# First attention phase: the mask as a matmul pass against four contraction rows and a mask on VectorE

## The chip, the cores and the metric

One core of one Trainium2 chip runs the whole program. The metric is the device time of one execution in microseconds; the kernel before has a median of 6519.89 us over 3 runs (6507.93 to 6523.45). In the text PE is TensorE, DVE VectorE, ACT ScalarE, POOL GpSimd, SP the engine whose queue issues most DMAs.

## The reference, cut to what matters

The network takes x of 32 sequences x 512 tokens x 256 channels and applies four residual blocks: a bucketed causal attention with a feed-forward block, a mixture of experts, an attention with ALiBi, and the mixture of experts again. The change is in the first. Its attention has 16 heads of 16 channels and buckets of 64 tokens; a query sees the whole bucket before its own and, causally, its own:

```python
h = _ln(x, ln1_g, ln1_b)
qkv = h @ w_qkv + b_qkv
q, k, v = jnp.split(qkv, 3, axis=-1)
kp = jnp.concatenate([jnp.zeros_like(kb[:, :1]), kb[:, :-1]], axis=1)   # the bucket before
kc = jnp.concatenate([kp, kb], axis=2)
scores = jnp.einsum('bnihd,bnjhd->bnhij', qb, kc) * scale
mask = (j < BUCKET) | (j - BUCKET <= i)
scores = jnp.where(mask, scores, -jnp.inf)
attn = jax.nn.softmax(scores, axis=-1)
ob = jnp.einsum('bnhij,bnjhd->bnihd', attn, vc).reshape(B, T, C)
x = x + ob @ w_out + b_out
h2 = _ln(x, ln2_g, ln2_b)
m = jax.nn.gelu(h2 @ w1 + b1, approximate=False) @ w2 + b2
```

## The kernel before

The program is four phases, one after the other; `phase_local` is the first. It works through the 32 sequences in *periods*, one a sequence, and in each period five stages run for five neighbouring sequences: F (load, first norm, q and k), S (values, and the maxima of the scores for the next sequence), A (the attention proper), O (output projection, second norm, feed-forward) and C (router). Every engine has an order of its own, written out by hand: a period is 40 score steps u, then 9 steps of the feed-forward part. An engine does the work of a step in the order written, and waits for others through semaphores, so a wait holds up all that is behind it on that engine.

The keys of a sequence, with one zero bucket ahead, are 5 tiles of 128 (the last of 64); the queries that can see a tile are up to 192 (QW). Heads come in 4 groups of 4. A *slot* is one key tile of one group, 20 a period; it is two steps (e = 0, 1), each for two heads. On PE step u is `scores` (L844 on): a bf16 matmul of the mask (L852: the identity against the mask's columns, zeros or -1e30), into the same PSUM tile the real one (L854) with 96 rows of stacked q and k parts plus one row that holds minus the query's maximum against ones. The tile has keys on its partitions and 2 x 192 query columns (2 x 128 for the first key tile, 2 x 64 and 64 keys for the last). ScalarE takes exp of it into `pr` (L651), which has two buffers, one a slot. In each odd step from 3 on, PE does `products` (L868) of the slot before, so that the products of slot s stand in step 2s + 3: four small matmuls (eight records) of exp and values, summed over the key tiles in one PSUM bank, with ones beside the values for the sums. They wait for ScalarE to have drained both score tiles of the slot.

The other work is hung on the steps. PE: two maxima matmuls for the next sequence in the steps u with u mod 5 = 0 or 2 (L879), and one job of a list at certain steps (`MISC`: values at 0, 2, 3, transposes, projections y at 12 and 14, zT at 16, 17, q/k at 18, 20, 22, 25, the router's logits at 19, its counts at 27, h2T at 30 and 32, mT at 39). DVE, in this order within a step: the masked maximum over keys (L743), the bias of the values (L726), and at given steps the statistics (L138, L144: C at 0, F at 1, O at 15), the normalisations (L154: x at 8, z at 12, h2 at 24), the division by the sums (L779, L781 at 4 to 7), y's residual (L788 at 12 and 14, waits for POOL's L614), the low parts of q/k (L768), and the router in small operations (19 to 29). The feed-forward part after step 40 is on PE (L956, L889), with gelu on ScalarE and four maxima a step.

What the change touches: `scores`, `products`, the DVE order of `phase_local`, the rows of QS and KS above STACK (96), which POOL fills at start by DMA, and the constants from the host.

Of the kernel before, what the change touches and what calls it, by code (L numbers as in the profile page):

```python
# [24 lines left out]
BF16 = mybir.dt.bfloat16  # L25
# [11 lines left out]
HG = 4  # L37
# [344 lines left out]


NKT, QW = 5, 3 * BUCKET

# [7 lines left out]
def phase_local(nc, ctx, used, a, d):  # L393
# [10 lines left out]

    STEPS = 2 * NG * NKT
    MISC = [(0, ("v", 0), "S"), (1, ("mT", 1), "A"), (2, ("v", 1), "S"), (3, ("v", 2), "S"), (4, ("n", 0), "O"),
# [14 lines left out]
    def max_jobs(u):  # L421


        if u < STEPS:
            return [2 * (u // 5) + u % 5 // 2] if u % 5 in (0, 2) else []
        return [k for k in (16 + 2 * (u - STEPS), 17 + 2 * (u - STEPS)) if k < TT * NPAIR]

    def sb(name, shape, dt=F32):
        return ctx.enter_context(nc.sbuf_tensor("l_" + name, shape, dt))
# [3 lines left out]

    ident, identb = sb("ident", [P, P]), sb("identb", [P, P], BF16)
    mask_q, mask_k = sb("mask_q", [P, QW]), sb("mask_k", [P, QW], BF16)
    w = {"tri": sb("tri", [P, P], BF16), "ones": sb("ones", [P, P], BF16),
# [32 lines left out]
    S = sems(nc, used, "l", """weights zeroed zero_ready cleared consts casts x_in statsF statsO statsC rstdF rstdO rstdC t0_ready hh_ready  # L469
        hi_ready bounced0 bounced1 stacked0 stacked1 m_in0 m_in1 pv_done sums_own t0_out y_in yb_ready h2_ready x_again  # L470
        res_ready x1_out z_ready gap_ready gap_exp picks_ready idx_ready sent f_own o_own c_own poolF_own poolR_own
# [24 lines left out]
    def _(sp):  # L496
        sp.dma_start(x[:], rows(a["x"], 0)).then_inc(S["x_in"], 16)
        load_all(sp, S["weights"], loads)
        sp.wait_ge(S["zero_ready"], 1)
        sp.wait_ge(S["casts"], 32)  # L500

# [75 lines left out]
    def _(pool):  # L577
# [6 lines left out]
        for p in range(2):  # L584
            pool.dma_start(KS[p][STACK:STACK + 1, :, :], a["c_one"]).then_inc(S["casts"], 16)
        chain_f = Chain(S["poolF_own"], pool, 5, S["pool_passed"])
# [106 lines left out]
    def _(dve):  # L693
# [14 lines left out]
        dve.wait_ge(S["weights"], LOADED)  # L708
        V.tensor_copy(identb[:], ident[:])
        V.tensor_copy(mask_q[:], masks[:, 0, :])  # L710
        V.tensor_copy(mask_k[:], masks[:, 1, :])
        V.tensor_copy(w["tri"][:], trif)
# [5 lines left out]
        def add_bias(i, p, q):  # L718
# [9 lines left out]
            ins.then_inc(free[k], 1)  # L728

        def period(i, p, on_now):  # L730
            n = i + 2
            for u in range(STEPS + FT + 1):
                for k in max_jobs(u) if "S" in on_now else ():
                    if k == 0 and "A" in on_now:
                        dve.wait_ge(full[JM.bank(("mT", 0))], JM.turn(n - 1, ("mT", 0)))
                    if k == 16 and "A" in on_now:
                        dve.wait_ge(full[JM.bank(("mT", 1))], JM.turn(n, ("mT", 1)))
                    at, hp, t = JS.bank(("s", k)), k // TT, k % TT
                    dve.wait_ge(full[at], JS.turn(i + 1, ("s", k)))
                    apart(dve, S["dve_passed"])  # L740
                    for e in range(2):
                        of_head = bank[at][:, e * QW:(e + 1) * QW]
                        ins = V.tensor_tensor_reduce(of_head, of_head, mask_q[:], 1.0, -3e38, ALU.add, ALU.max,  # L743
                                                     nm[:, t, 2 * hp + e:2 * hp + e + 1])
                    ins.then_inc(free[at], 1)
# [86 lines left out]
    def _(pe):  # L832
# [11 lines left out]
        def scores(i, p, u):  # L844

            g, kt, e = u // (2 * NKT), u // 2 % NKT, u % 2
            hp, (q0, q1, m0) = 2 * g + e, queries_of(kt)
            nk, nq = min(P, KPAD - kt * P), q1 - q0
            pe.wait_ge(free[e], JA.turn(i, ("st", u)))
            apart(pe, S["pe_passed"])  # L850
            to = bank[e][0:nk, 0:2 * nq].rearrange("p (h q) -> p h q", h=2)
            M.matmul(to, identb[0:nk, 0:nk], mask_k[0:nk, m0:m0 + nq].unsqueeze(1).broadcast_to([nk, 2, nq]),  # L852
                     start=True, stop=False)
            M.matmul(to, KS[p][0:STACK + 1, hp, kt * P:kt * P + nk], QS[p][0:STACK + 1, 2 * hp:2 * hp + 2, q0:q1],  # L854
                     start=False, stop=True).then_inc(full[e], 1)

        def products(i, p, slot):
# [4 lines left out]
            if kt == 0:  # L862
                pe.wait_ge(free[4], JO.turn(i, ("o", g)))
            for e in range(2):
                pe.wait_ge(free[e], JA.drained(i, ("st", 2 * slot + e)))
            apart(pe, S["pe_passed"])
# [880 lines left out]
def shape_constants():  # L1747
# [11 lines left out]
    qb, qi = b, j  # L1759
    mask_k = np.where((qb == kb + 1) | ((qb == kb) & (kj <= qi)), f(0), none)  # L1760
    c = {"c_ident": np.eye(P, dtype=f), "c_masks": np.stack([mask_q, mask_k], 1).astype(f)}
    c["c_tri"] = (q[:, None] <= q[None, :]).astype(f)
# [5 lines left out]
    c["c_spare"] = np.broadcast_to((NB * T + 1 + q[:, None]).astype(f), (P, TT)).copy()  # L1768
    c["c_one"] = np.ones((1, NPAIR, KPAD), f)

# [49 lines left out]
```

## Time and profile before

| | |
|---|---|
| median of 3 runs | 6519.89 us |
| the profiled execution | 6501.97 us, its span 6500.2 us |
| granted TensorE clock over the span | 0.933 |
| PE, DVE, ACT, POOL busy | 90%, 58%, 43%, 28% |
| first phase | 0 to about 2870 us |
| L852, mask matmuls | 1280, mean 304 ns |
| L854, score matmuls | 1280, mean 417 ns |

Busy time is the union of an engine's instructions. A matmul's record overlaps the next one's, so what a matmul costs PE is the distance between starts, not its duration. The granted clock is the share of 2.4 GHz: 1.00 is 2.4 GHz, 0.50 is 1.2 GHz.

### The profile page before, as it was taken

To read this page: it belongs to the slowest core of one execution; us is meant where nothing else is said; L and a number is where in the kernel's file an instruction comes from. 1 tells how busy PE (TensorE), PEld (TensorE's weight loads), DVE (VectorE), ACT (ScalarE), POOL (GpSimd) and SP (SyncE) were. 2 spreads that over 40 slices of the span, in tenths; PEclk is the share of its full clock that TensorE was granted. 3 is DMA by queue.
4 is the path that set the end of the run, shared out by engine and by line. 5 is a ranking of instruction groups with operands and counts; after the bars stand their busy time and mean duration, and the time that the engine had idled before them with its cause. 6 is when DMAs were issued, how large, how long until landed. Compare 5 with 4: busy or idle time off the path is not lost. (4 is left out here: it accounts for less than half of the span.)

```text
span 6500.2 us, 116260 instructions
## 1 busy us (share of the span) xinstructions
PE 5881.0 (90%) x34564; PEld 3569.5 (55%) x34564; DVE 3737.7 (58%) x12379; ACT 2808.1 (43%) x5409; POOL 1791.3 (28%) x1622
## 2 busy tenths in 40 slices
PE   4999999999999999987976999999999999999699
PEld 2566666666666666656962344444444344443598
DVE  4555555555555555534434777676766676675354
ACT  1333344433333443332322555555555555555233
POOL 1122222222222222223541222232222222322354
PEclk7999999999999999998987989898989999998799
DMA  8544455545444554404764555555554444442255
GB/s 208 110 101 103 104 109 112 106 103 101 93 93 90 96 99 94 71 21 111 157 117 85 102 101 102 99 103 101 102 98 94 87 86 86 86 89 47 66 109 90
DMA packets 480360, 638.10 MB, mean 98 GB/s; under 512 B 59939, under 2 KB 301881, under 8 KB 479772
## 3 DMA queue, kind: packets, MB, share of 16 engines
q1 hardware_dynamic: 418048, 562.36, 42.8%
q0 software_dynamic: 61760, 68.44, 6.1%
q8 instruction: 339, 5.55, 0.4%
q14 instruction: 213, 1.74, 0.1%
HBM read 342.11 MB, written 320.34 MB: 102 GB/s over the span
## 5 line engine op out<-in xcount | busy, mean ns | idle before, releaser
L1544 DVE TENSOR_REDUCE b_nm<-b_bank 128x1 f32<-128x512 f32 x2048 | 1299.5, 683 | 586.6 <-PE b_bank L1692 580.8
L1473 ACT ACTIVATE b_pr<-b_bank 128x512 f32<-128x512 f32 x2048 | 1112.9, 596 | 529.7 <-PE b_bank L1683 510.9
L743 DVE CUSTOM_DVE_ANT_0 l_bank<-l_bank,l_mask_q 128x192 f32<-128x192 f32 x2048 | 681.7, 386 | 804.8 <-PE l_bank L879 732.2
L1683 PE MATMUL b_bank<-b_QS,b_KS 53*128 53x512 f32 x2048 | 861.1, 503 | 137.2 <-ACT b_pr L1473 99.1
L1692 PE MATMUL b_bank<-b_KS,b_QS 52*128 52x512 f32 x2048 | 880.8, 497 | 95.9 <-DVE b_nm L1544 74.4
L651 ACT ACTIVATE l_pr<-l_bank 128x384 f32<-128x384 f32 (+2 forms) x1280 | 530.6, 425 | 639.1 <-PE l_bank L854 629.6
L1683 PEld LDWEIGHTS b_bank<-b_QS,b_KS 53*128 53x128 f32 x2048 | 342.7, 200 | 704.7 <-issue 373.4
L1619 PE MATMUL b_bank<-b_pr,b_VP 128*32 128x512 f32 x4096 | 623.1, 684 | 0.4
L854 PE MATMUL l_bank<-l_QS,l_KS 97*128 97x384 f32 (+2 forms) x1280 | 525.5, 417 | 0.0
L956 PE MATMUL l_bank<-l_nT,l_w 128*128 128x512 f32 x1024 | 493.4, 604 | 28.9 <-ACT l_mT L639 22.2
L639 ACT ACTIVATE l_parts<-l_bank,l_bf 128x512 f32<-128x512 f32 x256 | 175.9, 687 | 702.4 <-PE l_bank L956 702.4
L889 PE MATMUL l_bank<-l_w,l_parts 128*128 128x256 f32 x2048 | 478.6, 379 | 0.0
L889 PEld LDWEIGHTS l_bank<-l_w,l_parts 128*128 128x128 f32 x2048 | 389.1, 190 | 148.5 <-issue 107.1
L879 PE MATMUL l_bank<-l_KS,l_QS 96*128 96x192 f32 x2048 | 424.1, 309 | 45.0 <-DVE l_nm L743 22.0
L1692 PEld LDWEIGHTS b_bank<-b_KS,b_QS 52*128 52x128 f32 x2048 | 360.1, 198 | 188.5 <-DVE b_nm L1544 156.2
L852 PE MATMUL l_bank<-l_mask_k,l_identb 128*128 128x384 bf16 (+2 forms) x1280 | 389.4, 304 | 56.2 <-ACT l_pr L651 21.6
L287 POOL DMA_INDIRECT d_queue<-b_z,b_idx x256 | 253.3, 989 | 556.8 <-DVE b_idx L251 482.8
L879 PEld LDWEIGHTS l_bank<-l_KS,l_QS 96*128 96x128 f32 x2048 | 322.8, 196 | 146.0 <-issue 81.6
L1246 PE MATMUL e__bank<-e_w2p,e_h 128*128 128x256 f32 x3072 | 384.4, 285 | 0.7 <-DVE e_h L1188 0.7
L1232 PE MATMUL e__bank<-e_xT,e_w1p 128*128 128x512 f32 x1536 | 365.6, 394 | 11.8 <-DVE e_xT L1177 11.8
L1246 PEld LDWEIGHTS e__bank<-e_w2p,e_h 128*128 128x128 f32 x3072 | 372.7, 192 | 1.2 <-DVE e_h L1188 1.1
L1232 PEld LDWEIGHTS e__bank<-e_xT,e_w1p 128*128 128x128 f32 x1536 | 287.8, 190 | 70.2 <-issue 12.5
(229 smaller groups left out, 8941.9 us busy)
## 6 DMA issues: line engine op xcount, KB each, us to landing
l_QS<-d_q_parts SPq DMA_DIRECT2D x384, 128.0 KB, 7.2
l_KS<-d_k_parts SPq DMA_DIRECT2D x384, 128.0 KB, 7.8
b_QS<-d_q_parts SPq DMA_DIRECT2D x384, 128.0 KB, 6.7
b_KS<-d_k_parts SPq DMA_DIRECT2D x384, 128.0 KB, 7.2
e_x<-d_queue SPq DMA_DIRECT2D x64, 520.0 KB, 4.7
d_q_parts<-l_parts SPq DMA_DIRECT2D x64, 512.0 KB, 2.7
d_k_parts<-l_parts SPq DMA_DIRECT2D x64, 512.0 KB, 2.7
d_q_parts<-b_parts SPq DMA_DIRECT2D x64, 512.0 KB, 2.8
```

Of the source, the lines that this page charges most:

```text
L651: A.activation(pr[0:nk, slot % 2, 2 * e:2 * e + 2, 0:nq], bank[e][0:nk, 0:2 * nq].rearrange("p (h q) -> p h q", h=2), ACT.Exp).then_inc(fr ...
L743: ins = V.tensor_tensor_reduce(of_head, of_head, mask_q[:], 1.0, -3e38, ALU.add, ALU.max, nm[:, t, 2 * hp + e:2 * hp + e + 1])
L854: M.matmul(to, KS[p][0:STACK + 1, hp, kt * P:kt * P + nk], QS[p][0:STACK + 1, 2 * hp:2 * hp + 2, q0:q1], start=False, stop=True).then_inc( ...
L879: ins = M.matmul(bank[at][:, e * QW:(e + 1) * QW], QS[p][0:STACK, 2 * hp + e, t * P:(t + 1) * P], KS[p][0:STACK, hp, t * P:t * P + QW], st ...
L889: ins = M.matmul(bank[5 + q][:, t % 2 * C:(t % 2 + 1) * C], G[m % 4][:, t * P:(t + 1) * P], w2[:, m, :], start=m == 0 and t % 2 == 0, stop ...
L1232: ins = M.matmul(bank[k][:], w1[at][:, wp, c, m * P:(m + 1) * P], xT[:, xp, c, :], start=(c, wp, xp) == parts[0], stop=(c, wp, xp) == part ...
L1246: ins = M.matmul(bank[k][:, t % 2 * C:(t % 2 + 1) * C], h[:, hp, m, t * P:(t + 1) * P], w2[at][:, wp, m, :], start=(m, hp, wp) == parts[0] ...
L1473: A.activation(pr[:, slot % 2, 2 * (u % 2) + s, :], bank[k][:], ACT.Exp).then_inc(free[k], 1)
L1544: V.tensor_reduce(nm[:, k % TT, to:to + 1], bank[at][:], AX.X, ALU.max, negate=True).then_inc(free[at], 1)
L1619: ins = M.matmul(outputs[32 * s:32 * s + 32, :], VP[p][:, kt, HG * g + s, :], pr[:, slot % 2, s, :], start=kt == 0, stop=kt == TT - 1)
L1683: M.matmul(bank[k][:], of_parity(KS[p], s, ROWS + 1)[:, hp, kt * P:(kt + 1) * P], of_parity(QS[p], s, ROWS + 1)[:, hp, :], start=True, sto ...
L1692: M.matmul(bank[at][:], of_parity(QS[p], e, ROWS)[:, hp, t * P:(t + 1) * P], of_parity(KS[p], e, ROWS)[:, hp, :], start=True, stop=True).t ...
```

## The change

The mask is split in two. Which 64-query block sees which 64-key block goes into four more contraction rows: a key carries a one in the row of its block number modulo 4, and a query carries 0 in the two rows of the blocks that it sees and -2^100 in the others, so exp gives zero there. The causal triangle is applied after exp: DVE multiplies the columns of the own bucket by 0 or 1 (after a minimum with 3e38) in place in `pr`, one operation a slot for its four heads, 256 or 512 elements a partition. `products` waits for this and no longer for ScalarE. The mask matmul L852 and the tiles `identb` and `mask_k` are gone.

```diff
+    ROWS = STACK + 1 + CLASSES
...
-    ident, identb = sb("ident", [P, P]), sb("identb", [P, P], BF16)
-    mask_q, mask_k = sb("mask_q", [P, QW]), sb("mask_k", [P, QW], BF16)
+    ident = sb("ident", [P, P])
+    mask_q, causal = sb("mask_q", [P, QW]), sb("causal", [P, P])
...
-            pool.dma_start(KS[p][STACK:STACK + 1, :, :], a["c_one"]).then_inc(S["casts"], 16)
+            pool.dma_start(KS[p][STACK:ROWS, :, :], a["c_class_k"]).then_inc(S["casts"], 16)
+            pool.dma_start(QS[p][STACK + 1:ROWS, :, :], a["c_class_q"]).then_inc(S["casts"], 16)
...
+        def cut_causal(i, slot):
+
+            q0, q1, m0 = queries_of(slot % NKT)
+            nk, nq = min(P, KPAD - slot % NKT * P), min(q1 - q0, P - m0)
+            for e in range(2):
+                dve.wait_ge(free[e], JA.drained(i, ("st", 2 * slot + e)))
+                apart(dve, S["dve_passed"])
+            V.scalar_tensor_tensor(pr[0:nk, slot % 2, :, 0:nq], pr[0:nk, slot % 2, :, 0:nq], 3e38,
+                                   causal[0:nk, m0:m0 + nq].unsqueeze(1).broadcast_to([nk, HG, nq]),
+                                   ALU.min, ALU.mult).then_inc(S["pr_masked"], 1)
+
         def period(i, p, on_now):
             n = i + 2
             for u in range(STEPS + FT + 1):
+                if "A" in on_now and u % 2 == 0 and 0 < u <= STEPS:
+                    cut_causal(i, u // 2 - 1)
...
-            M.matmul(to, identb[0:nk, 0:nk], mask_k[0:nk, m0:m0 + nq].unsqueeze(1).broadcast_to([nk, 2, nq]),
-                     start=True, stop=False)
-            M.matmul(to, KS[p][0:STACK + 1, hp, kt * P:kt * P + nk], QS[p][0:STACK + 1, 2 * hp:2 * hp + 2, q0:q1],
-                     start=False, stop=True).then_inc(full[e], 1)
+            M.matmul(to, KS[p][0:ROWS, hp, kt * P:kt * P + nk], QS[p][0:ROWS, 2 * hp:2 * hp + 2, q0:q1],
+                     start=True, stop=True).then_inc(full[e], 1)
...
-            for e in range(2):
-                pe.wait_ge(free[e], JA.drained(i, ("st", 2 * slot + e)))
+            pe.wait_ge(S["pr_masked"], NG * NKT * i + slot + 1)
```

## Rows read from the trace of the kernel before

**Rows 1.** Sums by stretch: start:end, busy us of each engine (instructions), PEclk, DMA share, GB/s.

```profile
1000.00:2000.00 1000.00, 965.34 (x6243) 641.53 (x6242) 553.33 (x2611) 398.69 (x805) 240.97 (x244) 0.99 0.50 102
1414.03:1466.30 52.27, 50.27 (x399) 33.12 (x397) 36.25 (x162) 25.15 (x57) 16.34 (x17) 1.00 0.66 137
1466.30:1501.50 35.20, 32.70 (x144) 22.27 (x141) 12.35 (x66) 9.13 (x12) 4.10 (x5) 1.00 0.26 55
```

**Rows 2.** Groups by line and form, 1000 to 2500 us: count | busy us, mean ns | idle before.

```profile
L852 PE MATMUL l_bank<-l_mask_k,l_identb 128*128 128x384 bf16 x420 | 138.5, 330 | 11.1 <-ACT l_pr L651 11.1
```

**Rows 3.** PE in order of time: start, us, line, tiles, form, count [idle before].

```profile
1420.95 0.34 PE L852 MATMUL l_bank<-l_mask_k,l_identb 128*128 128x384 bf16 x1
...
1421.30 0.60 PE L934 MATMUL l_bank<-l_ident,l_oT 128*128 128x128 f32 x4
...
1425.89 0.24 PE L852 MATMUL l_bank<-l_mask_k,l_identb 64*64 64x128 bf16 x1
1426.06 0.27 PE L854 MATMUL l_bank<-l_QS,l_KS 97*64 97x128 f32 x1
...
1429.62 1.91 PE L944 MATMUL l_bank<-l_wo,l_nT 128*128 128x256 f32 x8
1431.38 0.33 PE L852 MATMUL l_bank<-l_mask_k,l_identb 128*128 128x384 bf16 x1
```

**Rows 4.** DVE groups by form, 1000 to 2500 us, and four statistics in order of time.

```profile
L768 DVE SCALAR_TENSOR_TENSOR l_parts<-l_bank,l_bqk,l_parts 128x512 fp32r<-128x512 f32 x72 | 54.1, 751 | 58.6 <-ACT l_parts L673 58.6
...
1417.17 1.39 DVE L138 BATCH_NORM_STATS2 l_stC<-l_res 128x6 f32<-128x256 f32 x4
```

**Rows 5.** DVE in order of time, same period.

```profile
1420.52 0.38 DVE L144 BATCH_NORM_AGGREGATE l_mvF<-l_stF 128x2 f32<-128x6 f32 x4
...
1436.13 0.69 DVE L788 TENSOR_TENSOR l_y<-l_bank,l_y 128x512 f32<-128x512 f32 x1 [5.33 <-POOL l_y L614]
1436.96 1.39 DVE L154 TENSOR_SCALAR l_z<-l_res,l_mvC,l_rsC 128x256 f32<-128x256 f32 x4
...
1460.54 0.16 DVE L251 TENSOR_TENSOR l_idx<-l_s,l_r 128x8 uint32<-128x8 f32 x1
```

**Rows 6.** PE in order of time: products, and PE's wait for y.

```profile
1419.58 0.43 PE L868 MATMUL l_bank<-l_pr,l_VP 128*32 128x128 f32 x8
...
1426.63 0.53 PE L868 MATMUL l_bank<-l_pr,l_VP 128*32 128x192 f32 x8
...
1435.15 0.53 PE L868 MATMUL l_bank<-l_pr,l_VP 128*32 128x192 f32 x8
...
1436.97 0.63 PE L162 MATMUL l_bank<-l_ident,l_rows 128*128 128x128 f32 x4 [0.89 <-DVE l_y L788]
...
1439.33 0.53 PE L868 MATMUL l_bank<-l_pr,l_VP 128*32 128x192 f32 x8
...
1452.38 0.53 PE L868 MATMUL l_bank<-l_pr,l_VP 128*32 128x192 f32 x8
...
1455.67 0.53 PE L868 MATMUL l_bank<-l_pr,l_VP 128*32 128x192 f32 x8
...
1459.31 0.32 PE L868 MATMUL l_bank<-l_pr,l_VP 64*32 64x64 f32 x8
...
1465.91 0.53 PE L868 MATMUL l_bank<-l_pr,l_VP 128*32 128x192 f32 x8
```

**Rows 7.** Sums by stretch, as in rows 1: two places with a lower granted clock.

```profile
4050.00:4150.00 100.00, 92.18 (x474) 40.39 (x472) 68.59 (x169) 54.59 (x104) 25.27 (x25) 0.86 0.54 102
6000.00:6300.00 300.00, 243.36 (x1484) 210.44 (x1483) 122.31 (x339) 91.79 (x168) 120.88 (x87) 0.84 0.40 82
```

**Rows 8.** POOL in order of time, same period.

```profile
1423.51 1.04 POOL L611 TENSOR_TENSOR l_rsF<-l_rtF,l_half 128x4 f32<-128x4 f32 x1
...
1433.63 2.38 POOL L614 TENSOR_TENSOR l_y<-l_y,l_bo 128x1024 f32<-128x1024 f32 x1 [9.09 <-DMA l_y<-d_x]
...
1443.26 2.35 POOL L620 TENSOR_TENSOR l_res<-l_res,l_bf 128x1024 f32<-128x1024 f32 x1
```

More of the change, by code:

```diff
@@ L381 @@
 HALF_DMAS = 12
+CLASSES = 4
 NKT, QW = 5, 3 * BUCKET
@@ L469, in phase_local @@
     S = sems(nc, used, "l", """weights zeroed zero_ready cleared consts casts x_in statsF statsO statsC rstdF rstdO rstdC t0_ready hh_ready
-        hi_ready bounced0 bounced1 stacked0 stacked1 m_in0 m_in1 pv_done sums_own t0_out y_in yb_ready h2_ready x_again
+        hi_ready bounced0 bounced1 stacked0 stacked1 m_in0 m_in1 pv_done pr_masked sums_own t0_out y_in yb_ready h2_ready x_again
         res_ready x1_out z_ready gap_ready gap_exp picks_ready idx_ready sent f_own o_own c_own poolF_own poolR_own
@@ L499, in _ @@
         sp.wait_ge(S["zero_ready"], 1)
-        sp.wait_ge(S["casts"], 32)
+        sp.wait_ge(S["casts"], 64)
         def row_of_maxima(f, buf, s):
@@ L708, in _ @@
         dve.wait_ge(S["weights"], LOADED)
-        V.tensor_copy(identb[:], ident[:])
         V.tensor_copy(mask_q[:], masks[:, 0, :])
-        V.tensor_copy(mask_k[:], masks[:, 1, :])
+        V.tensor_copy(causal[:], masks[:, 1, 0:P])
         V.tensor_copy(w["tri"][:], trif)
@@ L846, in scores @@
             g, kt, e = u // (2 * NKT), u // 2 % NKT, u % 2
-            hp, (q0, q1, m0) = 2 * g + e, queries_of(kt)
+            hp, (q0, q1, _) = 2 * g + e, queries_of(kt)
             nk, nq = min(P, KPAD - kt * P), q1 - q0
@@ L1759, in shape_constants @@
     qb, qi = b, j
-    mask_k = np.where((qb == kb + 1) | ((qb == kb) & (kj <= qi)), f(0), none)
-    c = {"c_ident": np.eye(P, dtype=f), "c_masks": np.stack([mask_q, mask_k], 1).astype(f)}
+    causal = ((qb == kb + 1) | ((qb == kb) & (kj <= qi))).astype(f)
+    c = {"c_ident": np.eye(P, dtype=f), "c_masks": np.stack([mask_q, causal], 1).astype(f)}
     c["c_tri"] = (q[:, None] <= q[None, :]).astype(f)
@@ L1768, in shape_constants @@
     c["c_spare"] = np.broadcast_to((NB * T + 1 + q[:, None]).astype(f), (P, TT)).copy()
-    c["c_one"] = np.ones((1, NPAIR, KPAD), f)
+    key_of, query_of = np.arange(KPAD) // BUCKET, np.arange(T) // BUCKET + 1
+    classes = np.arange(CLASSES)
+    own = key_of[None, :] % CLASSES == classes[:, None]
+    c["c_class_k"] = np.concatenate([np.ones((1, NPAIR, KPAD), f), np.broadcast_to(own[:, None, :], (CLASSES, NPAIR, KPAD)).astype(f)])
+    seen = (query_of[None, :] - classes[:, None]) % CLASSES <= 1
+    c["c_class_q"] = np.broadcast_to(np.where(seen, f(0), f(-2.0 ** 100))[:, None, :], (CLASSES, NH, T)).copy()
     def cut(v):
```

## The prediction

> **What bounds the kernel now.** I read the sums by stretch first, then the groups by form, then one period in order of time on PE and on DVE, and last the waits. The kernel is four phases; only the first one is touched (0 to about 2870 of the span's 6500.2 us). There PE is busy 96.5% of a steady stretch at a granted clock of 0.99, DVE 55% [rows 1]. The first phase runs one sequence a period, 32 of them with attention. The period followed below begins at 1414.03 (the first score matmul) and the next at 1501.53: 87.5 us; the one after takes 86, so 86.8 on average. It has two halves. For 52.3 us the 40 score steps run, PE 50.3 busy and DVE 36.3; then for 35.2 us the feed-forward part, PE 32.7 and DVE 12.4 [rows 1]. So PE sets the time, and 55% of DVE is an average over a half where it is 69% busy and one where it has two thirds idle. The change loads the first half alone.
>
> **What is removed.** Each step of the scores is a bf16 mask matmul and the real one. The pair with 384 columns takes 0.35 us from its start to the next one's (1420.95 to 1421.30); 384 columns at 2.4 GHz are 0.16 of that, so the pass goes for 0.15 to 0.16 and 0.19 is left [rows 2, 3]. With 256 columns it gives 0.10 (256 columns by the same clock, 0.107), and in the 64-row block 0.17 (1425.89 to 1426.06, the start of its real matmul). A period has 24, 8 and 8 of these: 24 x 0.15 + 8 x 0.10 + 8 x 0.17 = 5.8 us. Over 32 periods 185 us, if nothing took the place of the passes. The four added contraction rows I cost at nothing: they add no column, and the matmuls over 128 rows keep the same pace a column (eight records of 256 columns in 1.76 us, 0.22 each, two passes of 0.107) [rows 3]. At start they bring DMAs of 2 x (92 + 131) KB; at the 137 GB/s of a busy stretch [rows 1] that is 3 us. I take 0, as the weights and fills load beside them, and keep 3 as the other end.
>
> **What is added on DVE.** 20 masks a period: 12 of 128x512 elements, 8 of 256 a partition. No row shows this form in SBUF. From below: four 128x256 operations out of SBUF take 1.39 us in all, 0.41 the first and 0.33 for each more [rows 4], so 512 elements cost 0.33 + 0.27 = 0.60 of DVE and some 0.67 until a waiting engine sees them; from above the same operation of 128x512 out of PSUM takes 0.751 [rows 4]. I take 0.65 and 0.40, the lower end, as its operands are in SBUF. Together 12 x 0.65 + 8 x 0.40 = 11.0 us. DVE's first half goes to 47 us busy: it would fit into 52, were it free to choose the order.
>
> **The order is what costs.** The mask of slot s stands on DVE at the head of step 2s+2, behind everything that DVE does in the steps up to 2s+1; PE does the products of slot s in step 2s+3, in order, and until now waited there for ScalarE alone. Behind these products on PE stand the maxima and the projections, and on many of those DVE's next step waits. So a DVE that runs late now stops PE, and a PE that stops makes DVE later. I walk the period with today's durations, times from its start; unlisted products have no stall. PE: score step 0.19 (0.15 with 256 columns), products 0.46, two maxima 0.2 to 0.3, four transposes 0.45, a group of 8 projection matmuls 1.75 (1429.62 to 1431.38) [rows 3].
> - Slot 0: PE arrives at 5.05. DVE has the statistics of two tiles first and is done at 6.87 (1420.52 + 0.38 - 1414.03) [rows 5]; masked at 7.25. Today 5.55 (1419.58) [rows 6]: 1.7 late. (There are 20 such starts; the first, the last and six between stand in the rows, the others come from the same view.)
> - Slots 1, 2, 3: DVE's bias for the values, its n rows and its maxima of the odd steps stand ahead, and come from what PE did just before. Masked at 9.9, 12.75 and 15.7, against 8.13, 10.55 and 12.60 (1426.63): 3.1 late. Slots 4 and 5 pass without a stall (17.8, 20.6: 2.8 late, as the passes are gone).
> - Slot 6: at step 12 DVE waits until 22.10 for POOL's y, which hangs on a DMA and not on PE (5.33 us of idle today), then adds (0.7) and normalises z until 24.3 [rows 5]. Masked at 24.95 against products at 21.12 today (1435.15) [rows 6]: 3.8 late. POOL's add takes 2.38 and waited 9.09 for the DMA [rows 8]. Today PE loses 0.89 a little later to the same y [rows 6]; that is inside this.
> - Slot 7: DVE has y's second half, maxima and four statistics as those of [rows 4] ahead: 29.05 against 25.30 (1439.33), 3.75 late. To slot 10 PE gains on it with three projections in a row: 40.1 against 36.85, 3.25 late.
> - Slot 11: the low part of q/k (0.75 [rows 4]), then six small routing operations (1.2): 43.3 against 38.35 (1452.38), 4.95 late. Slot 12: its mask stands behind the low part of the last q/k, which waits for the projection that PE does after the products of slot 11, and for ScalarE: 48.05 against 41.64 (1455.67), 6.4 late [rows 5, 6].
> - Slot 13 behind maxima and the first ranks: 50.8 against 43.60, 7.2 late. Slot 14 behind the rest of the ranks, 2.7 us of small operations that end at 46.66 today (1460.54 + 0.16): 53.95 against 45.28 (1459.31), 8.7 late [rows 5, 6].
> - Slots 16, 17, 18: products, maxima, DVE's maxima (0.71) and mask in a ring: 61.95 against 51.88 (1465.91), 10.1 late.
>
> Slot 19 has the long transposes and maxima for cover. From there PE runs the second half as today, as DVE is busy for 12.4 of its 35.2 us [rows 1]. The start of that half is 10.1 us late. In every other period POOL's y comes 1.3 us sooner (20.8 for 22.1 at the middle), which I let take 1.2 off those: 9.5 a period. 28 periods have all the stages: 266 us. The first two and the last two, with less on DVE, I put at 3 + 8 + 7 + 5 = 23. At a full clock the sum is +290 us, the 185 saved being already inside.
>
> **The clock.** In 52 + 10 = 62 us PE then has 47 to 48 us of work, 76% busy. The granted clock falls in this kernel where PE is broken up: 0.86 in a stretch at 92% busy in a later phase, 0.84 in one at 81%, against 1.00 in the first half today [rows 1, 7]. I take 0.87 for it, an estimate between the two. That is 26% of 62 us at 1.2 GHz, where PE does 8.1 us of full-speed work less; PE works three quarters of that time (6), and of this I let the stalls take up somewhat under half: 3.5 us a period, 100 in all. Bounds: 0 and 8 a period (0 to 225).
>
> Sum: the profiled execution took 6501.97 (span 6500.2), 18 under the median of the runs, 6519.89. 6502 + 290 + 100 = 6892; I say 6890, and leave the 18 to the range.
>
> **Two places where POOL is near.** A mask reads pr and causal from SBUF. POOL's add to res (2.35 us) starts at 29.23 [rows 8] and, as y's statistics come 0.7 later, would run to 32.2; the mask of slot 8 falls at 30.7. Its root chain for x has an operation of 1.04 us (9.48 to 10.52) [rows 8] where the mask of slot 1 falls. The page "SBUF — State Buffer" of the Trainium skill (Who interferes with whom) says that a DVE instruction with two SBUF inputs and a GpSimd instruction that reads SBUF block each other entirely, the later one waiting. No row of today has a large DVE operation of that kind, so this trace neither bears it out nor denies it. As a mechanism from rows: slot 8's mask would end at 32.2 rather than 31.4, slot 1's 1 us later: +1 to +2.5 us a period, 30 to 75 in all. It is a rival of its own, below.
>
> **Rivals.**
> - *The ring without the clock.* PE keeps 0.97 to 1.00. For it: the first half has waits of 0.89 us and keeps 1.00 today [rows 1, 6]. Against: the low rows just named. 6502 + 290 = 6790. Chance 0.24.
> - *The ring, POOL's block and a deeper fall of the clock.* 290 + 50 + 200: 7040. For it: masks fall on POOL's long operations; against: these are 3 in 87 us. Chance 0.14.
> - *Only the fixed waits count.* DVE catches up wherever it doesn't wait for POOL, for instance if the mask costs 0.4 us and not 0.65. Then 1.7 at slot 0, 3 at y, less 3.5 of passes saved after: +1 to +2 a period, 6530 to 6560, a third of that within what a measurement can tell. Against: the ring of slots 11 to 18 has no cover. Chance 0.06.
> - *Faster: PE stays the bound.* Its place is each product; it wins if the mask is done before PE arrives, that is if DVE is never more than one step behind. Then the 185 us are the gain: 6320 to 6340. It needs DVE to lag by under 0.8 us at slots 0, 6, 11 and 14, where today's rows put it at 1.3 to 3.9. Chance 0.05. That the mask pass isn't what PE gives up is ruled out by the diff: it is dropped for all 40 steps.
>
> Forecast 0.51. Range: 6690 to 7080 takes in the forecast, the ring without the clock, and most of the third; it leaves out the two low cases (0.11) and the top of the third. Slower by over 0.3% (about 20 us, what a measurement of this kernel tells from none) 0.93, within 0.02, faster 0.05.
>
> **What would show it.** Right: 20 DVE operations a period at 0.60 to 0.75 us, period 96 to 101 us, with the second half unchanged at 35; idle on PE before the products, released by DVE's mask, 12 to 16 us a period, longest at slots 0, 6, 7, 12 and 14; granted clock of the first half 0.8 to 0.93. Wrong: PE over 90% busy in the first phase, or products still released by ScalarE, or the loss spread into the second half. What breaks the number most is the clock and a mask over 0.75 us: each 0.1 on it is 1.1 us a period, 30 in all.

## The result and the profile after

The changed kernel takes 7279.5 us (7270.2 to 7293.0, 4 runs) against 6519.4: a ratio of 1.117, interval 1.115 to 1.119. It is slower, as forecast, but by 760 us and not by 390; the prediction of 6890 (range 6690 to 7080) missed. The profiled execution has a span of 7282.7 us. Of the 782.5 us more in the span, 758 are in the first phase (2941 before, 3699 after, from its first matmul to the next phase's). The third phase, whose code is the same, took 25 us more (2679, 2704). The first phase, counted to the next one's first matmul, ends at 2974 in the kernel before, and not at 2870.

Sums by stretch of the kernel after, as in [rows 1]: a steady stretch, then the two halves of one period (it begins at 1776.47).

```profile
1000.00:2000.00 1000.00, 830.89 (x4463) 544.63 (x4464) 546.16 (x2200) 305.95 (x617) 194.05 (x188) 0.81 0.41 80
1776.47:1846.46 69.99, 54.82 (x351) 36.00 (x350) 47.02 (x176) 24.63 (x55) 19.87 (x20) 0.80 0.59 113
1846.46:1886.54 40.08, 36.48 (x151) 23.89 (x150) 13.96 (x72) 9.57 (x14) 1.51 (x2) 0.88 0.11 29
```

The page's slices, PE and its clock (each digit is a tenth, over 182 us):

```profile
PE   4888888888878888888879779989999998999699
...
PEclk7787878878878788788789879888988998899799
```

The first phase is the digits up to the 21st: PE at 7 or 8 (4 in the first) and the clock at 7 or 8 in every slice, so the loss is spread evenly and not at one place.

PE's busy share fell from 96.5% to 83%, and the granted clock from 0.99 to 0.81. The second half takes 40.1 us for 35.2, at a clock of 0.88 for 1.00; but its 40.1 still hold the wait and the products of slot 18, and the 35.2 of [rows 1] begin behind them. From behind these products to the next period it is 37.6 us for 35.2, in a stretch in which the change does nothing. DVE is busy for 47.0 us of the first half, as the prediction has it; but the half is 70 us long.

PE in order of time in that period, the products that wait (start, us, ..., [idle before <- who ended it]), as in [rows 6]; L882 is the products and L741 DVE's mask:

```profile
1784.01 0.54 PE L882 MATMUL l_bank<-l_pr,l_VP 128*32 128x128 f32 x8 [2.26 <-issue]
...
1794.29 0.79 PE L882 MATMUL l_bank<-l_pr,l_VP 128*32 128x192 f32 x8 [1.69 <-DVE l_pr L741]
...
1808.20 0.87 PE L882 MATMUL l_bank<-l_pr,l_VP 128*32 128x192 f32 x8 [2.35 <-DVE l_pr L741]
...
1824.29 0.53 PE L882 MATMUL l_bank<-l_pr,l_VP 128*32 128x192 f32 x8 [1.86 <-DVE l_pr L741]
...
1830.94 0.53 PE L882 MATMUL l_bank<-l_pr,l_VP 128*32 128x192 f32 x8 [1.94 <-DVE l_pr L741]
1834.33 0.87 PE L882 MATMUL l_bank<-l_pr,l_VP 128*32 128x192 f32 x8 [1.78 <-DVE l_pr L741]
...
1848.18 0.87 PE L882 MATMUL l_bank<-l_pr,l_VP 128*32 128x192 f32 x8 [1.41 <-DVE l_pr L741]
```

These are slots 0, 3, 7, 11, 12, 13 and 18. The same matmuls of 192 columns are recorded at 0.53 us in some places and at 0.87 in others: the latter ran at 1.2 GHz. In the group of the products the new wait stands beside the count (1000 to 2000 us, PE):

```profile
L882 PE MATMUL l_bank<-l_pr,l_VP 128*32 128x192 f32 (+2 forms) x1440 | 108.0, 379 | 157.1 <-DVE l_pr L741 130.3 <-issue 26.8
```

The waits of the same stretch, after (who waits <- for whom: sum in us, count, longest):

```profile
DVE l_bank L760 <- PE l_bank L893: 294.0, 160, 4.7
...
PE l_bank L882 <- DVE l_pr L741: 130.3, 105, 3.9
```

In the same list of the kernel before stands DVE's wait, and no wait of the products:

```profile
DVE l_bank L743 <- PE l_bank L879: 254.5, 147, 2.7
```

(L893 and L879 are PE's maxima matmuls, L760 and L743 the maxima on DVE.) After the change both directions of the ring are there: PE waits 130 us for the mask, and DVE waits for PE's maxima matmuls, 33 us a period where it was 22.

**The period's budget.** Means over 25 inner periods, from the trace of each kernel. Idle is the sum of the gaps ahead of PE's instructions, and the halves are parted in both kernels at the last score step, so that the wait and the products of slot 18 count in the second:

| | period | first half | its idle | its clock | second half | its clock |
|---|---|---|---|---|---|---|
| before | 86.8 | 51.8 | 1.6 | 0.99 | 35.0 | 1.00 |
| after | 111.9 | 72.3 | 16.3 | 0.78 | 39.6 | 0.87 |

PE has 15.7 us more idle a period (14.7 and 1.0). Its work, which is the time less the idle, has lost the mask passes and yet takes 5.8 us more in the first half (50.2 to 56.0) and 3.6 more in the second (33.4 to 37.1).

### The profile page after: what moved, and what is told of

Its sections match the earlier page's. It is cut to its first block and busy times, and to the rows that moved or that the text cites. A ratio compares the mean times of both kernels' runs of the same rounds, so it can differ in the third digit from the quotient of the medians.

```text
span 7282.7 us, 115987 instructions
## 1 busy us (share of the span) xinstructions
PE 6179.0 (85%) x33284; PEld 3732.1 (51%) x33284; DVE 4155.5 (57%) x13018; ACT 2806.4 (39%) x5409; POOL 1828.8 (25%) x1624
## 3 DMA queue, kind: packets, MB, share of 16 engines
q14 instruction: 229, 1.88, 0.1%
## 5 line engine op out<-in xcount | busy, mean ns | idle before, releaser
L760 DVE CUSTOM_DVE_ANT_0 l_bank<-l_bank,l_mask_q 128x192 f32<-128x192 f32 x2048 | 685.1, 385 | 1094.3 <-PE l_bank L893 1031.9
L882 PE MATMUL l_bank<-l_pr,l_VP 128*32 128x192 f32 (+2 forms) x5120 | 384.4, 379 | 532.7 <-DVE l_pr L741 450.3
L869 PE MATMUL l_bank<-l_QS,l_KS 101*128 101x384 f32 (+2 forms) x1280 | 612.4, 508 | 34.8 <-issue 19.5
L970 PE MATMUL l_bank<-l_nT,l_w 128*128 128x512 f32 x1024 | 567.5, 682 | 15.8 <-issue 10.8
L893 PE MATMUL l_bank<-l_KS,l_QS 96*128 96x192 f32 x2048 | 501.9, 354 | 49.7 <-DVE l_nm L760 26.2
L882 PEld LDWEIGHTS l_bank<-l_pr,l_VP 128*32 128x32 f32 (+1 forms) x5120 | 127.3, 123 | 771.5 <-issue 770.9
L893 PEld LDWEIGHTS l_bank<-l_KS,l_QS 96*128 96x128 f32 x2048 | 396.8, 239 | 186.6 <-issue 117.1
L741 DVE SCALAR_TENSOR_TENSOR l_pr<-l_pr,l_causal 128x512 f32<-128x512 f32 (+2 forms) x640 | 411.8, 648 | 87.8 <-ACT l_pr L656 57.0
L869 PEld LDWEIGHTS l_bank<-l_QS,l_KS 101*128 101x128 f32 (+1 forms) x1280 | 284.9, 231 | 181.0 <-issue 172.7
```

The lines of the kernel that those rows point to most:

```text
L869: M.matmul(to, KS[p][0:ROWS, hp, kt * P:kt * P + nk], QS[p][0:ROWS, 2 * hp:2 * hp + 2, q0:q1], start=True, stop=True).then_inc(full[e], 1)
L893: ins = M.matmul(bank[at][:, e * QW:(e + 1) * QW], QS[p][0:STACK, 2 * hp + e, t * P:(t + 1) * P], KS[p][0:STACK, hp, t * P:t * P + QW], st ...
L970: ins = M.matmul(to[:], w1[:, c, k * P:(k + 1) * P], nT[:, c, :], start=c == 0, stop=c == CT - 1)
```

## The experiments

Each table entry further below is from the same measure. The first four take the change apart.

**No mask at all.** The mask pass stays dropped, DVE's operation goes too:

```diff
-                if "A" in on_now and u % 2 == 0 and 0 < u <= STEPS:
-                    cut_causal(i, u // 2 - 1)
...
-            pe.wait_ge(S["pr_masked"], NG * NKT * i + slot + 1)
+            for e in range(2):
+                pe.wait_ge(free[e], JA.drained(i, ("st", 2 * slot + e)))
```

> Leaves the causal mask out entirely: no mask pass on PE, no mask on DVE, products wait for ScalarE as in the kernel before. Theory 'ring and clock' (PE stands at the products behind a late DVE, and the broken-up PE then loses its clock): with the DVE wait gone both go. The passes give 5.8 us a period, less what the fixed wait for y takes back (some 1.5): 6340 to 6400 us, granted clock of the first phase 0.97 or more. Rival 'the passes carried the clock' (PE falls under what keeps its clock as soon as the passes are gone, whatever DVE does): clock below 0.9 here too and over 6600 us.

Measured: 6501.8 us, ratio 0.998 (0.996 to 0.999), 10 runs. Sum of the stretch, as above:

```profile
1000.00:2000.00 1000.00, 928.25 (x5782) 621.08 (x5781) 552.54 (x2629) 394.19 (x800) 234.89 (x241) 0.97 0.51 101
```

The clock is there (0.97 from 200 to 2700 us, with 0.99 before), so dropping the passes alone doesn't bring the fall to 0.81. The time lies between the two theories, 102 us over the first one's range and 98 under the rival's: the gain is 1.2 us a period and not 4.3 to 5.8. PE's work is 4.1 us shorter, and its idle 2.9 us longer (4.2 for 1.6 in the first half). The waits name a reason for the idle. DVE stands for POOL's y 5.6 us a period on average (61.4 us in 11 waits, 1000 to 2000 us) where it was 4.0 (47.5 in 12), and at the longest more than the 5.33 us of [rows 5]:

```profile
1418.00 0.69 DVE L803 TENSOR_TENSOR l_y<-l_bank,l_y 128x512 f32<-128x512 f32 x1 [7.06 <-POOL l_y L619]
```

What a pass takes is seen in PE's order of time, in both kernels from four transposes to the next products, first with the pass (the kernel before) and then without (this one):

```profile
1421.30 0.60 PE L934 MATMUL l_bank<-l_ident,l_oT 128*128 128x128 f32 x4
1421.73 0.33 PE L852 MATMUL l_bank<-l_mask_k,l_identb 128*128 128x384 bf16 x1
1421.76 0.47 PE L854 MATMUL l_bank<-l_QS,l_KS 97*128 97x384 f32 x1
1422.16 0.53 PE L868 MATMUL l_bank<-l_pr,l_VP 128*32 128x192 f32 x8
```

```profile
1401.64 0.44 PE L867 MATMUL l_bank<-l_QS,l_KS 101*128 101x384 f32 x1
1401.92 0.60 PE L947 MATMUL l_bank<-l_ident,l_oT 128*128 128x128 f32 x4
1402.28 0.42 PE L867 MATMUL l_bank<-l_QS,l_KS 101*128 101x384 f32 x1
1402.63 0.53 PE L881 MATMUL l_bank<-l_pr,l_VP 128*32 128x192 f32 x8
```

It is 0.86 us with the pass and 0.71 without, so the pass of 384 columns takes 0.15. Counted from the start of the scores alone it would be 0.08 (0.43 and 0.35): without the pass the record of the score matmul begins 0.07 sooner behind the transposes, and that is part of the gain.

**The load without the wait.** DVE does the same operations on a tile of its own:

```diff
-            V.scalar_tensor_tensor(pr[0:nk, slot % 2, :, 0:nq], pr[0:nk, slot % 2, :, 0:nq], 3e38,
+            after(dve, S["pr_masked"], NG * NKT * i + slot)
+            V.scalar_tensor_tensor(spare[0:nk, :, 0:nq], causal[0:nk, m0:m0 + nq].unsqueeze(1).broadcast_to([nk, HG, nq]), 3e38,
...
-            pe.wait_ge(S["pr_masked"], NG * NKT * i + slot + 1)
+            for e in range(2):
+                pe.wait_ge(free[e], JA.drained(i, ("st", 2 * slot + e)))
```

> DVE does the same 20 operations a period at the same places, of the same size, on a tile of its own; the products wait for ScalarE as before, so the output lacks the causal mask. 'Ring and clock': DVE's load stays, the direct wait of PE goes; PE is held only through PSUM banks that DVE drains late. 6400 to 6650 us, clock 0.93 or more. Rival 'load' (11 us more on DVE and its blocking by POOL cost by themselves, PE would wait for the banks anyway): over 7000 us, clock about 0.8 as after the change.

Measured: 6699.2 us, ratio 1.028 (1.026 to 1.031), 49 us over the range of the first theory and 300 under the rival. The load alone costs 7.0 us a period over the kernel with no mask:

```profile
1000.00:2000.00 1000.00, 912.92 (x5363) 605.60 (x5362) 640.29 (x2649) 364.41 (x739) 234.38 (x223) 0.91 0.48 95
```

DVE is busy for 640 us (546 in the change, whose periods are longer), PE at 91%, the clock at 0.91. It is not the bulk, so "load" as the whole cause falls; but of the 760 us it leaves 180.

**The wait without the load.** Order and waits of the change, 4 columns a head in the operation:

```diff
-            V.scalar_tensor_tensor(pr[0:nk, slot % 2, :, 0:nq], pr[0:nk, slot % 2, :, 0:nq], 3e38,
-                                   causal[0:nk, m0:m0 + nq].unsqueeze(1).broadcast_to([nk, HG, nq]),
+            V.scalar_tensor_tensor(pr[0:nk, slot % 2, :, 0:4], pr[0:nk, slot % 2, :, 0:4], 3e38,
+                                   causal[0:nk, m0:m0 + 4].unsqueeze(1).broadcast_to([nk, HG, 4]),
```

> All waits and the order are those of the changed kernel, but the DVE operation takes 4 columns a head (about 0.1 us and not 0.68), so most of the causal mask is left out. 'Ring and clock', with the order as the main cost: the stalls at slots 0, 6, 11, 12 and 14 stay, about 5 of the 10 us of lateness a period; 6650 to 6850 us, clock 0.85 to 0.93. Rival 'duration': without the 0.68 us nothing is late and it runs as the kernel with no mask, under 6450 us.

Measured: 7074.7 us, ratio 1.086 (1.084 to 1.089): above the range that I gave it, and far from the rival's. The place in DVE's order alone costs 19.4 us a period over the kernel with no mask, with 12.7 us of idle in the first half:

```profile
1000.00:2000.00 1000.00, 859.54 (x4716) 567.21 (x4712) 510.79 (x2331) 321.46 (x645) 192.56 (x202) 0.85 0.43 85
```

Over the same 1000 us DVE is less busy (511 us) than in the kernel with no mask (553), though per period, which is longer, it is more; and PE's clock is at 0.85 for 0.97. Taking nearly all the work out of the mask gives back 7.0 of the 25.1 us. The operation isn't tiny everywhere: 0.16 to 0.18 us in most slots, but at slot 8, where POOL's add has begun before it, it ends with the add:

```profile
1703.67 2.35 POOL L625 TENSOR_TENSOR l_res<-l_res,l_bf 128x1024 f32<-128x1024 f32 x1
...
1704.23 1.83 DVE L741 SCALAR_TENSOR_TENSOR l_pr<-l_pr,l_causal 128x16 f32<-128x16 f32 x1
```

**One slot of slack.** A third buffer for the exponentials, products two steps later; all else as in the change:

```diff
-    pr, oT = sb("pr", [P, 2, HG, QW]), sb("oT", [P, NG, T])
+    pr, oT = sb("pr", [P, 3, HG, QW]), sb("oT", [P, NG, T])
...
-                if "A" in on_now and u % 2 == 1 and 0 < u // 2 <= NG * NKT:
-                    products(i, p, u // 2 - 1)
+                if "A" in on_now and u % 2 == 1 and 1 < u // 2 <= NG * NKT + 1:
+                    products(i, p, u // 2 - 2)
```

> The changed kernel with three buffers for the exponentials instead of two, and the products one slot later (step 2s+5 in place of 2s+3; ScalarE's copies of the outputs two steps later). Computes all. Theory 'ring': two more steps of slack take PE's waits for the mask away and leave DVE's load; near the run with the load and no wait, 6650 to 6800 us, clock 0.88 to 0.93. Rival 'DVE is simply behind': over 7000 us.

Measured: 6701.8 us, ratio 1.027 (1.025 to 1.029), the same as the load with no wait. Its sum, the same stretch:

```profile
1000.00:2000.00 1000.00, 914.08 (x5272) 604.93 (x5272) 622.37 (x2601) 360.44 (x723) 234.47 (x224) 0.89 0.48 94
```

All masks are computed and applied, and 578 us are gone. So the ring between PE and DVE, and what hangs on it, is 578 of the 760 us; with this slack little is left of the direct wait:

```profile
PE l_bank L882 <- DVE l_pr L741: 29.8, 31, 2.2
```

130.3 us of waits for the mask have become 29.8. Over half of what is left is slot 12, with 1.98 us a period of 3.66: there the mask now falls on POOL's other add to res, and takes 1.88 us. What this costs was not tested.

```profile
1553.29 2.35 POOL L627 TENSOR_TENSOR l_res<-l_res,l_y 128x1024 f32<-128x1024 f32 x1 [10.63 <-DVE l_rows L154]
...
1554.31 1.88 DVE L741 SCALAR_TENSOR_TENSOR l_pr<-l_pr,l_causal 128x512 f32<-128x512 f32 x1
```

**Work put into the stalls.** In eight steps just ahead of the longest waits the score matmul is issued again and again:

```diff
+FILL = {3: 8, 9: 9, 17: 7, 25: 6, 27: 6, 29: 10, 37: 3, 39: 7}
...
+            for again in range(1 + FILL.get(u, 0)):
+                ins = M.matmul(to, KS[p][0:ROWS, hp, kt * P:kt * P + nk], QS[p][0:ROWS, 2 * hp:2 * hp + 2, q0:q1],
+                               start=True, stop=True)
+            ins.then_inc(full[e], 1)
```

> The changed kernel with PE work put into its stalls: in the score steps 3, 9, 17, 25, 27, 29, 37 and 39, just before the products that wait longest for DVE (1.0 to 2.7 us each), the score matmul is issued 3 to 10 times more with the same values, 56 a period and some 9 us at the full clock. Nothing leaves the path. Theory 'the clock is two thirds of the loss' (16 of 25 us a period, because PE is broken up): more work, less time: 6950 to 7200 us, clock of the first phase 0.86 or more. Rival 'the low clock only fills time that PE waits anyway': 7280 or more, up to 7400 where the fillers outlast the stall.

Measured: 7200.9 us (7161.8 to 7213.2), ratio 1.103 (1.101 to 1.106), just over the upper end of what I expected and clear of the rival. Sum of the same stretch as above:

```profile
1000.00:2000.00 1000.00, 882.38 (x5046) 606.40 (x5045) 564.14 (x2238) 317.75 (x630) 200.46 (x192) 0.86 0.42 83
```

1792 matmuls more than in the change, nothing taken off any path, and 79 us less time. The clock went from 0.81 to 0.86. This shows that the low clock is on the path, and that work in place of idle raises it; it does not show how much of the loss it is, as the fillers took time of their own and left 11.3 us of idle.

**Score matmuls twice.** The same in all steps, 1280 more:

```diff
+            for again in range(2):
+                ins = M.matmul(to, KS[p][0:ROWS, hp, kt * P:kt * P + nk], QS[p][0:ROWS, 2 * hp:2 * hp + 2, q0:q1],
+                               start=True, stop=True)
+            ins.then_inc(full[e], 1)
```

> The changed kernel with each score matmul issued twice (same values): PE has about as much more work as the dropped mask passes, DVE and the waits unchanged. 'Ring and clock': the second matmuls mostly stand in the stalls and hold the clock up: 7150 to 7350 us against 7280, clock of the first phase above 0.81. Rival 'the clock hangs on nothing that work in the stalls changes' with PE's work on the path: 7280 + 100 to 185 = 7380 to 7465, clock 0.81.

Measured: 7271.8 us, ratio 1.115 (1.110 to 1.119), clock 0.86 for 0.81 over the same stretch:

```profile
1000.00:2000.00 1000.00, 855.49 (x4828) 587.99 (x4829) 549.79 (x2213) 307.39 (x620) 194.17 (x189) 0.86 0.42 82
```

More work on PE costs no time here, but two things stand against each other in that: in the first half PE's work is 3.8 us longer and its idle 2.9 shorter, and in the second half the work is 1.7 us shorter, at a clock of 0.93 for 0.87. So this run does not show that PE's work is off the path.

**POOL's add.** The add of the feed-forward bias cut to 4 elements:

```diff
-                chain_r.link(V.tensor_tensor(res[:], res[:], everywhere(bf2), ALU.add))
+                chain_r.link(V.tensor_tensor(res[:, 0:1, 0:4], res[:, 0:1, 0:4], bf2[:, 0:4].unsqueeze(1), ALU.add))
```

> The changed kernel with POOL's add of the second bias to the residual (2.35 us, just ahead of slot 8's mask) cut to 4 elements, so that bias is left out of most of the output. Slot 8's mask took 2.2 us in the changed kernel and 0.69 in all other slots. Theory 'POOL's add blocks the mask': slot 8's mask at 0.69, 1.5 us a period less of DVE, 7190 to 7250 us. Rival 'it is the order of DVE's waits': slot 8 stays at 2.2 us and the time at 7280.

Measured: 7281.8 us, ratio 1.117. The first theory was right on the mask and wrong on the time. DVE and POOL of the change in order of time, at slot 8 of the period above:

```profile
1809.23 2.35 POOL L625 TENSOR_TENSOR l_res<-l_res,l_bf 128x1024 f32<-128x1024 f32 x1
...
1810.53 1.61 DVE L741 SCALAR_TENSOR_TENSOR l_pr<-l_pr,l_causal 128x512 f32<-128x512 f32 x1
```

The mask takes 1.61 us in this period, of which POOL's add covers the first 1.05.

The mask of slot 8 had a median of 2.21 us in the change, and has 0.69 here. The groups of the 512-element mask by form (1000 to 2500 us), of the change and then of this kernel:

```profile
L741 DVE SCALAR_TENSOR_TENSOR l_pr<-l_pr,l_causal 128x512 f32<-128x512 f32 x165 | 132.4, 803 | 23.6 <-ACT l_pr L656 16.5 <-DVE l_slot L238 4.9
```

```profile
L741 DVE SCALAR_TENSOR_TENSOR l_pr<-l_pr,l_causal 128x512 f32<-128x512 f32 x165 | 113.1, 685 | 24.9 <-ACT l_pr L656 17.7 <-DVE l_slot L238 4.9
```

With that, the period is 111.5 for 111.9: at slot 8 PE had only 0.4 us of wait for the mask, so that most of the 1.5 us was not on its path.

**The causal pass made narrow.** Block rows as in the change, the causal part again on PE, over the own bucket's columns:

```diff
+            nc_ = min(nq, P - m0)
+            M.matmul(to[:, :, 0:nc_], identb[0:nk, 0:nk], mask_k[0:nk, m0:m0 + nc_].unsqueeze(1).broadcast_to([nk, 2, nc_]),
+                     start=False, stop=True).then_inc(full[e], 1)
```

> The block rows of the change, but the causal part stays a bf16 mask pass on PE, over the columns of the own bucket alone: 256 of 384 columns, 128 of 256; nothing on DVE. Computes all. By the columns it saves 32 x 0.053 = 1.7 us a period, 54 us. Theory from the run without any mask (5.8 us of passes gone, 1.2 us a period gained, the fixed wait for y and the clock took the rest): 6495 to 6520. Rival 'columns count in full': 6465.

Measured: 6528.2 us, ratio 1.002 (1.000 to 1.003), 12 runs. No gain, and above both expectations. The pass also stands second here, behind the score matmul. Whether the order or the width did that was not taken apart.

**The fixed wait.** SP's load of y moved ahead of 12 stacking transfers, in four kernels. The edit is the same in all:

```diff
+            if "O" in on_now:
...
+                sp.dma_start(y[:], rows(d["x2"], i - 1)).then_inc(S["y_in"], 16)
             if "S" in on_now:
...
                 stack_half(sp, QS[1 - p], KS[1 - p], 1, bounce, stacked[1], BUCKET)
             if "A" in on_now:
                 drained(n, ("mT", 1))
                 row_of_maxima(1, p, i)
-            if "O" in on_now:
...
-                sp.dma_start(y[:], rows(d["x2"], i - 1)).then_inc(S["y_in"], 16)
```

In the kernel before:

> The kernel before the change, with SP's load of y for the output stage moved ahead of the 12 transfers of the second half's stacking at the head of a period. Computes all. PE's wait for y (0.89 us in every other period, less in the others) goes: up to 1 us a period, 6490 to 6515. Rival: the transfers it is moved past come late in its place, 6520 or more.

Measured: 6491.5 us, ratio 0.995 (0.993 to 0.997), 12 runs: as expected, a small gain. What DVE's y waits for in the same stretch, which was POOL before:

```profile
DVE l_y L788 <- PE l_bank L944: 21.1, 22, 1.1
```

In the kernel with no mask:

> The kernel with no causal mask at all (the causal mask is left out), with y's load moved likewise. Without it 5.8 us of passes less gave a period of 85.6 for 86.8, PE idle 4.2 us in the first half for 1.6, clock 0.96 for 0.99. Theory 'the fixed wait for y and the clock after it took the gain of the passes': idle under 2 us, clock 0.98 or more, period 81.5 to 83, 6370 to 6430 us. Rival 'another wait comes next' (ScalarE, the ring through the banks): idle stays over 3 us, 6470 or more.

Measured: 6382.8 us, ratio 0.979 (0.977 to 0.982).

```profile
1000.00:2000.00 1000.00, 951.67 (x6065) 643.93 (x6064) 585.75 (x2755) 409.71 (x833) 245.16 (x252) 0.99 0.52 105
```

Period 81.65 for 86.4 in the kernel above, which has the passes: 4.7 us of time are gained. PE's work is 6.3 us shorter (83.9 to 77.6 over the whole period) and its idle 1.5 longer. Some 0.7 of the 6.3 can be the clock, an estimate: PE worked 2.7 us a period in stretches at 1.2 GHz above and 1.2 us here, and half of the difference would be saved at 2.4. So the passes themselves are 5.6 to 6.3 us of work. Step by step, from the matmul ahead to the one behind, a pass of 384 columns takes 0.16 us at most places and 0.07 behind products, one of 256 columns 0.11, and one in the 64-row block some 0.3. The idle came to 2.2 us, just over the 2 that I gave. With the narrow pass:

> Block rows, causal part as a narrow pass on PE, y's load moved. Computes all. Narrowing gave nothing by itself (period 86.8). If y's wait took it: the 1.7 us of columns come back and y's wait goes, 6440 to 6490. If a pass costs its weight switch and not its columns: as the kernel before with y early.

Measured: 6487.3 us, ratio 0.995 (0.993 to 0.996), period 86.4. That is within both expectations, and no better than the kernel before with the same move. From the matmul ahead to the one behind, the narrow pass saves 0.04 us at most places, where 128 columns less would be 0.05. Yet PE's work over the period is the same (83.9 and 83.8), at a clock of 0.97 for 0.98 in the first half. So the width does count in its place, and where the saving goes is open; that a pass costs as a step and not by its width is not shown. This kernel and the one before with y early are the two that compute everything and are faster than the kernel before, by half a per cent. With the masks on DVE a slot later:

> Three buffers, products a slot later, DVE mask as in the change, y's load moved. Computes all. Without the move 6702, PE idle 6.9 us in the first half at a clock of 0.88. If y's wait makes half of that: 6560 to 6640. If it is DVE's load in the steps before and after: 6680 to 6710.

Measured: 6636.2 us, ratio 1.018 (1.015 to 1.021), at the upper end of the first expectation: 66 us of the 182 that it was behind, a third and not half.

The kernels in order of PE's idle in the first half (same measure as above):

| kernel | idle, us | clock, first half | second | period, us |
|---|---|---|---|---|
| before, y early | 1.0 | 0.98 | 1.00 | 86.4 |
| before | 1.6 | 0.99 | 1.00 | 86.8 |
| no mask, y early | 2.2 | 0.99 | 1.00 | 81.7 |
| no mask | 4.2 | 0.96 | 1.00 | 85.6 |
| load, no wait | 6.7 | 0.92 | 0.89 | 92.5 |
| a slot later | 6.9 | 0.88 | 0.93 | 93.3 |
| stalls filled | 11.3 | 0.85 | 0.90 | 109.0 |
| wait, tiny operation | 12.7 | 0.82 | 0.90 | 104.9 |
| scores twice | 13.4 | 0.83 | 0.94 | 111.2 |
| after | 16.3 | 0.78 | 0.87 | 111.9 |

## Why the prediction was wrong, step by step

- **That the mask's place in DVE's order costs, and the passes don't pay for it: right.** The products wait for L741, above all at slots 0, 2, 3, 7, 11, 12, 13, 17 and 18, and not for ScalarE. The slack experiment takes 578 us away.
- **The mask's duration: right.** 0.60 to 0.75 said, 0.65 taken; 0.67 to 0.69 measured, slot 8 apart, and 0.41 to 0.43 for 256 elements, DVE's first half 47.0 busy for 47.
- **The stalls: right in sum, partly wrong in place.** 12 to 16 us of idle forecast, 14.7 more in the first half measured. But slots 6 and 14, which I put among the longest, have 0.03 and 0.24 us on average: PE arrives at slot 6 at 28.9 us, after POOL's y, since it is already 7 us later than before at slots 5 and 6, where my walk had 2.8. Slot 0 has 2.68, slot 3 1.93, slot 7 2.35 and slots 11 to 13 1.8 to 2.0 each.
- **What a pass is worth: right in sum.** 5.8 us a period said, 5.6 to 6.3 of PE's work in the pair with y early. The 0.15 and 0.10 hold at most places, the 64-row block gives more than the 0.17 and a pass behind products less than the 0.15. Only 4.7 us of it became time, as the idle grew by 1.5. The four added rows, which I put at nothing, are in both kernels without a mask, and no loss shows there.
- **The clock: this is the step that failed.** I took 0.87 in the first half and 1.00 in the second, and 3.5 us a period. It was 0.78 and 0.87. The budget gives its price: the work is 9.4 us longer although 6.3 us of passes are gone, so 15.7 us a period, where the upper bound I gave was 8. Of this some 12 are in the first half and some 4 in the second. An estimate from the clock itself comes out near it: at a mean clock of 0.78 and 0.87, 0.22 of the 56.0 us of work and 0.13 of the 37.1 would be gone at the full clock, 17 us, where before the change it was half a microsecond. Two errors are in it. I set the level from two stretches of other phases [rows 7], in which PE is 81% and 92% busy, and halfway between them, although the first half was to be 76% busy. And I costed the second half at nothing, since no wait is added there, while the clock comes back late in it; "the loss spread into the second half" was a sign of being wrong that I had named. The idle less the passes is 15.7 - 6.3 = 9.4 a period, against 9.5 in my sum. 9.4 + 15.7 = 25.1, the whole difference; for 30 periods or so 280 and 470 us, for 290 and 100.
- **That stalls take up part of the clock's loss: wrong, and part of the same step.** I let them take nearly half of 6 us. In net they took none: the idle is 15.7 us longer, and my walk at the full clock has 9.5 + 5.8 = 15.3. A reason would be that the slower PE also comes later with what DVE waits for; that is argued and not shown. Since each drives the other, the split of 9.4 and 15.7 is one of accounts, not of two causes; that the wait in its place sets off both is what the slack kernel shows, and that the clock is on the path, the filled one.
- **The rival with POOL's block and a deeper clock** gave 7040 and had the clock's direction right; its block exists (2.21 for 0.69 us at slot 8). That agrees with the page "SBUF — State Buffer" of the Trainium skill, Who interferes with whom: two SBUF inputs on DVE against a reading GpSimd. It is worth nothing measurable in the change, as the run without the add shows, and I had priced it at 30 to 75. At slot 1, where I had also put a block, there is none: the mask takes 0.67 us though POOL's operation of 1.04 us on 128x4 elements overlaps it. There the measurement differs from the page, by which the later one would wait. The 7040 is 240 us too low all the same, and not for POOL's sake.
- **The faster rival** asked that PE be the bound after the change. Even with no mask at all, that gave 15 us and not 185, until y's load was moved (137).

Open: the third phase runs 2679 us in the kernel before and 2681 to 2717 in the others, with no pattern that I can name; what POOL's add costs the kernel with the products a slot later; and the exact share of the clock in the ring.

## What to carry to other kernels

When work moves from the engine that bounds to one that is half idle, ask where in that engine's order it lands: a result wanted one step later, behind work that itself hangs on the first engine, makes a ring, and two steps more of slack were worth 578 us here where a nearly free operation was worth 205. Count the idle that a wait puts on PE twice: as idle, and as clock on all the work around it, in the stretches behind it also. And price a dropped matmul from the start of the matmul ahead of it to the start of the one behind, with and without it: from its own start alone half of its 0.15 us is missed.

## What the runs showed of the hardware

- Stalls of 0.9 to 2.7 us on average each, nine of them in and just behind a half of 72 us, brought the granted clock of that half to a mean of 0.78, and it read 0.87 in the dense stretch behind it. Extra matmuls in the stalls made the whole program faster by 79 us.
- A DVE operation of 128x512 with two SBUF inputs takes 0.69 us, and 2.21 when POOL's 2.35 us add has begun 0.69 us before it. It ends 0.55 us after the add, which keeps its length. One of 128x16 elements takes 0.17 us, and 1.83 in the same place. POOL operations of 1.04 us on 128x4 elements that overlapped it did not lengthen it.
- A bf16 pass of 384 columns between two matmuls of this kernel costs PE 0.16 us at most places and 0.07 directly behind products, one of 256 columns 0.11, and one of 128 columns in the 64-row block some 0.3, each from the start of the matmul ahead to the start of the one behind.
